# Adding the attention residual on VectorE out of PSUM instead of on TensorE with a ScalarE copy

## The chip, the cores and the metric

The kernel runs on one core of a Trainium2 chip. Its engines are TensorE (PE, with its weight loads as PEld), VectorE (DVE), ScalarE (ACT), GpSimd (POOL) and SyncE (SP, which here only issues DMAs). Each engine works through its own instruction stream in order, and semaphores order the streams against each other. The metric is the device time of one execution in microseconds (us); the time of several runs is given by its median.

## The reference

One block of a transformer with adaptive layer norms, for 16 batches of 256 tokens of 128 features:

```python
mod = (silu(c) @ wmod).reshape(16, 6, 1, -1)            # sa, ca, ga, sb, cb, gb
h = layernorm(x) * (1 + ca) + sa
q, k = relu(h Wq^T) / sqrt(8), relu(h Wk^T) / sqrt(8)   # 16 heads of 8
v, u = h Wv^T, silu(h Wu^T)
out = q @ (k^T v)                                       # per head, no softmax
x2 = x + ga * ((srms_norm(out) * u) Wo^T)               # the residual that the change moves
h = layernorm(x2) * (1 + cb) + sb
p = softmax(h @ gate_w); e = argmax(p)                  # one of 8 experts for each token
return x2 + gb * p[e] * (gelu(h @ w1[e] + b1[e]) @ w2[e] + b2[e])
```

All tensors are float32.

## The kernel before

The program has two stages. The first does everything up to the routing, batch by batch; the second works through 39 tiles of 128 tokens that were sorted by expert (`transpose_rows`, `up`, `down` on TensorE, `rows_T` and `hidden` on ScalarE, `weights` and `tile` on VectorE, `scatter` on GpSimd).

The first stage is a software pipeline, written out by hand for each engine as a function `turn(t)`. In turn t, step n of the pipeline is at batch t - n (`t.live(n)` says whether there is such a batch), so that up to nine batches are in flight. There are 24 turns, 0 to 23. Turns 8 to 15 are the ones in which every step is live; they run as two passes of a hardware loop of four turns each, all others are written out. The order of the lines in an engine's `turn` is the order of its instructions; no scheduler changes it.

The steps that matter here, with the lines of the profile:

- Step 2: ScalarE normalises x into `xn` (L568), TensorE transposes it (L1051), ScalarE scales it into `hT` (L585), TensorE makes k, v, u and q (L1082, L1108, L1109).
- Step 3: ScalarE copies k, v, q and tanh u out of PSUM (L574 to L577); TensorE makes kv (L1059) and the attention (L1103); ScalarE reads it twice, as `sq` (L620) and `att_sb` (L621); VectorE makes `silu_u` (L786).
- Step 4: GpSimd makes `gain` (L483) from `inv` and `silu_u`, VectorE `gated` (L864), TensorE transposes it (L1130).
- Step 5: ScalarE copies `gatedT` (L581). TensorE multiplies x by the identity into `proj_ps` (L1070) and adds the output projection onto it (L1073). ScalarE copies the sum out of PSUM into `x2_sb` (L611) and signals `x2_done`. VectorE takes its statistics (`bn_stats`, L844 and L855, `bn_aggr`, L869), and SP stores it to HBM (L355). In the profile x2_sb reads as "x_sb", since numbers in names are left out.
- Step 7: ScalarE normalises x2 into `xn2` (L590, "xn" in the profile), TensorE transposes it (L1087), ScalarE scales it into `h2T` (L615), TensorE makes the router's logits (L1119).
- Step 8: VectorE runs the router: `top`, `logit_d`, `score`, `best`, `onehot`; TensorE counts ranks from `onehot` (L1093 to L1097); VectorE makes `place` (L832, L835), the running `ends` (L836, `next_row`), and the row numbers (L859); GpSimd scatters the tokens to the expert's rows with indirect DMAs (L509).

The inverse roots of both layer norms and of the attention norm of a turn are one chain of eight VectorE instructions (`root`, L720 to L734) on a common tile `nrm`; it ends in `inv` (L734), and with `mean_var` gives `shift` (L852). The ScalarE instructions L568 and L590 of the next turn use `inv` and `shift`: at the start of its turn ScalarE waits for `shift_done`.

The second stage begins with a fetch of the first expert tile (SP, L377). It is issued in turn 21 behind the waits for the scatters of the first 12 batches, of which the last is issued in turn 19, and behind that turn's own DMA of gate rows (L361), which waits for the same scatter.

Of the kernel before, what the change touches and what calls it, by code (L numbers as in the profile page):

```python
# [23 lines left out]
ALU = mybir.AluOpType  # L24
ACT = mybir.ActivationFunctionType
# [5 lines left out]
T = SEQ // P  # L31
# [13 lines left out]
RING = 4  # L45
# [72 lines left out]
def adaln_block(nc, x, Wq, Wk, Wv, Wu, Wo, gate_w, w1, b1, w2, b2, c, wmod, out):  # L118
# [5 lines left out]
    with ctx:  # L124
        def sb(name, shape, dt=F32):
            return ctx.enter_context(nc.sbuf_tensor(name, shape, dt))

        def sem(name):
            return ctx.enter_context(nc.semaphore(name))
# [5 lines left out]
        ident = sb("ident", [P, P])  # L135
# [35 lines left out]
        wo_gate = sb("wo_gate", [P, BATCHES, D])  # L171

        x_sb = sb("x_sb", [P, BATCHES, T, D])
# [22 lines left out]
        x2_sb = sb("x2_sb", [P, RING, T, D])  # L196
# [22 lines left out]
        start = sb("start", [P, EXPERTS])  # L219
# [34 lines left out]
        proj_ps = ps[:, 6, 0:SEQ]  # L254
# [36 lines left out]
        wo_done, proj_ready, x2_done = sem("wo_done"), sem("proj_ready"), sem("x2_done")  # L291
        x2_stored = [sem(f"x2_stored{s}") for s in range(RING)]
# [234 lines left out]
        def _(sc):  # L527
# [33 lines left out]
            def turn(t):  # L561
# [3 lines left out]
                if t.live(2):  # L565
                    b, s = t.b(2), t.slot(2)
# [4 lines left out]
                if t.live(3):  # L571
                    b, s = t.b(3), t.slot(3)
# [5 lines left out]
                if t.live(5):  # L578
                    b, s = t.b(5), t.slot(5)
                    sc.wait_ge(gatedT_ready, b + 1)  # L580
                    nc.scalar.activation(gatedT[:, s % PAIR, :], gatedT_ps, ACT.Copy).then_inc(gatedT_done, 1)  # L581
                if t.live(2):
                    b, s = t.b(2), t.slot(2)
# [3 lines left out]
                if t.live(7):  # L587
                    b, s = t.b(7), t.slot(7)
# [9 lines left out]
                if t.live(8):  # L598
                    b, s = t.b(8), t.slot(8)
# [3 lines left out]
                    if not (isinstance(b, int) and b < RING):  # L603
                        sc.wait_ge(scattered[s], 16 * (T * t.lap(8) + 1))
                    nc.scalar.activation(rows[:, s, :, ROW_H:ROW_H + D], h2_ps.rearrange("p (t d) -> p t d", t=T), ACT.Copy).then_inc(h2_done, 1)
                if t.live(5):
                    b, s = t.b(5), t.slot(5)
                    sc.wait_ge(proj_ready, b + 1)
                    if not (isinstance(b, int) and b < RING):
                        sc.wait_ge(x2_stored[s], 16 * (t.lap(5) + 1))  # L610
                    nc.scalar.activation(x2_sb[:, s, :, :].rearrange("p t d -> p (t d)"), proj_ps, ACT.Copy).then_inc(x2_done, 1)  # L611
                if t.live(7):
                    b, s = t.b(7), t.slot(7)
                    sc.wait_ge(xn2T_ready, b + 1)
# [2 lines left out]
                if t.live(3):  # L617
                    b, s = t.b(3), t.slot(3)
# [3 lines left out]
                if at(t, LAST_TURN - 1):  # L622
                    rows_T(0, 0)

            turns(sc, turn)


# [17 lines left out]
        def _(dve):  # L645
# [59 lines left out]
            def turn(t):  # L705
# [134 lines left out]
                    rest(3)  # L840
                if t.live(5):

                    dve.wait_ge(x2_done, b5 + 1)
                    nc.vector.bn_stats(st2[:, 0, :], x2_sb[:, s5, 0, :])  # L844
                if t.live(8):
# [98 lines left out]
            dve.wait_ge(c_step, 1)  # L944
            nc.vector.tensor_scalar(c_silu[:, :], c_twice[:, :], 0.5, None, ALU.mult).then_inc(c_step, 1)
            turn(Turn(0))
            dve.wait_ge(mod_ready, 1)
            nc.vector.tensor_copy(modT[:, 0::2, :], modT_ps[:, 0::2, :])
            nc.vector.tensor_scalar(modT[:, 1::2, :], modT_ps[:, 1::2, :], 1.0, None, ALU.add).then_inc(mod_done, 1)
            turn(Turn(1))  # L950

            dve.wait_ge(mod_ready, 2)
# [13 lines left out]
            nc.vector.tensor_copy(next_row[:, :], region[:, :]).then_inc(place_step, 1)  # L966

            turns(dve, turn, first=2)


# [18 lines left out]
        def _(pe):  # L989
# [6 lines left out]
            for n, j in enumerate((0, 1, 3, 4)):  # L996
                last = nc.tensor.matmul(ps[:, 2, n * BATCHES:(n + 1) * BATCHES], wmod_sb[:, j * D:(j + 1) * D], c_silu[:, :],
                                        start=True, stop=True)
# [47 lines left out]
            def turn(t):  # L1046
                if t.live(2):
                    b, s = t.b(2), t.slot(2)
# [4 lines left out]
                if t.live(3):  # L1053
                    b, s = t.b(3), t.slot(3)
# [6 lines left out]
                if t.live(5):  # L1061

                    b, s = t.b(5), t.slot(5)
                    if isinstance(b, int) and b == 0:
                        pe.wait_ge(wo_done, 1)
                    else:
                        pe.wait_ge(x2_done, b)
                    if isinstance(b, int) and b == 2:
                        pe.wait_ge(wo_done, GROUPS)
                    nc.tensor.matmul(proj_ps, ident[:, :], x_sb[:, bass.ds(b, 1), :, :].rearrange("p o t d -> p (o t d)"), start=True, stop=False)  # L1070
                    pe.wait_ge(gatedT_done, b + 1)
                    for n in range(T):
                        last = nc.tensor.matmul(proj_ps[:, n * D:(n + 1) * D], gatedT[:, s % PAIR, n * P:(n + 1) * P],  # L1073
                                                wo_gate[:, bass.ds(b, 1), :].rearrange("p o d -> p (o d)"), start=False, stop=(n == T - 1))
                    last.then_inc(proj_ready, 1)
                if t.live(2):
                    b, s = t.b(2), t.slot(2)
# [5 lines left out]
                if t.live(7):  # L1083
                    b, s = t.b(7), t.slot(7)
# [4 lines left out]
                if t.live(8):  # L1089

                    b, s = t.b(8), t.slot(8)
# [6 lines left out]
                if t.live(3):  # L1098
                    b, s = t.b(3), t.slot(3)
# [5 lines left out]
                if t.live(2):  # L1105
                    b, s = t.b(2), t.slot(2)
# [3 lines left out]
                if t.live(7):  # L1110
                    b, s = t.b(7), t.slot(7)
# [14 lines left out]
                if t.live(4):  # L1126
                    b, s = t.b(4), t.slot(4)
# [14 lines left out]
            def step(j):  # L1142
# [3 lines left out]
                down(j - 1, j - 1, (j - 1) % TRI)  # L1146

            turns(pe, turn)


# [45 lines left out]
```

## Time and profile before

| what | value |
|---|---|
| time of three runs | 215.91, 216.17, 214.75 us (median 215.91) |
| time of the profiled execution | 215.3 us |
| its span, first to last instruction | 213.5 us |
| busy in the span: PE, PEld | 179.3 us (84%), 154.4 us (72%) |
| busy in the span: DVE, ACT, POOL | 134.0 us (63%), 141.2 us (66%), 120.5 us (56%) |
| steady turns of the first stage | from 40 to 95 us |
| first expert tile on TensorE | at 117.76 us |

The busy shares are means over two stages. A busy time counts an instruction from start to end, and instructions of one engine overlap: the next may start before the one ahead has ended. In rows of the timeline the first two numbers are the start and the time from the start of the first to the end of the last of the "x" instructions put together in the row.

### The profile page before, as it was taken

What the parts mean: (1) busy time and instruction counts of PE and PEld (TensorE: products, weight loads), DVE (VectorE), ACT (ScalarE), POOL (GpSimd) and SP (SyncE); (2) the same over time, 40 slices, a digit from 0 to 9 for tenths busy, and PEclk for the clock granted to TensorE, in tenths of its full rate; (3) what the DMA queues carried; (4) which work ended last, traced back from release to release, by engine and by line L of the source; (5) the groups of instructions that cost most, each with busy time, mean ns of one, the idle gap of its engine ahead of it and who ended that gap; (6) DMA issues with size and microseconds to landing.
All of it is one profiled execution on the core that took longest, in us unless ns stands there. A gap on an engine that the chain in (4) does not pass through costs nothing.

```text
span 213.5 us, 6243 instructions
## 1 busy us (share of the span) xinstructions
PE 179.3 (84%) x1345; PEld 154.4 (72%) x1346; DVE 134.0 (63%) x762; ACT 141.2 (66%) x461; POOL 120.5 (56%) x140
## 2 busy tenths in 40 slices
PE   1788968999999999997640899999999999999800
PEld 1545646887787788875430899999999999999700
DVE  1766899899999999889970347754344343434200
ACT  2336657899999999987480466657666667667400
POOL 7212663135554555556552328888778787787840
PEclk9999999999999999999965579999999999999965
DMA  5538351117982898857646532478765656434100
GB/s 169 169 87 276 124 135 44 48 49 192 154 240 70 249 169 282 214 115 108 131 112 189 149 105 56 38 122 151 133 127 89 96 100 85 51 28 37 15 0 0
DMA packets 30570, 25.14 MB, mean 118 GB/s; under 512 B 3977, under 2 KB 28113, under 8 KB 30545
## 3 DMA queue, kind: packets, MB, share of 16 engines
q1 hardware_dynamic: 22784, 17.34, 34.7%
q0 software_dynamic: 7472, 7.39, 18.1%
q8 instruction: 9, 0.15, 0.3%
q14 instruction: 17, 0.13, 0.3%
q10 hardware_dynamic: 288, 0.13, 0.2%
HBM read 15.34 MB, written 9.95 MB: 118 GB/s over the span
## 4 chain that ended last, share of the span: by engine, by line
PE 69%; DVE 11%; DMA 6%; issue 5%; ACT 3%; POOL 3%; SPq 0%; POOLq 0%; ACTq 0%
PE ps L1031 17%; PE ps L1042 16%; PE ps L1082 5%; PE ps L1059 4%; PE ps L1109 4%; DMA got<-row_table 3%; PE ps L1103 3%; PE ps L1073 3%; PE ps L1108 2%; PE ps L1070 2%; PE ps L1018 2%; PE ps L1119 2%; POOL out_dram L473 2%; DMA wmod_sb<-in_L_wmod_dram 2%; PE ps L1087 2%
## 5 line engine op out<-in xcount | busy, mean ns | idle before, releaser
L473 POOL DMA_INDIRECT out_dram<-res,dst_no x39 | 61.7, 1581 | 15.3 <-issue 13.7
L550 ACT ACTIVATE actT<-ps,b1T 128x128 f32<-128x128 f32 x156 | 44.6, 368 | 26.2 <-PE ps L1031 25.8
L509 POOL DMA_INDIRECT row_table<-rows,row_no x32 | 31.9, 995 | 35.8 <-DVE row_no L859 28.9
L1031 PE MATMUL ps<-tT,w_tile 128*128 128x128 f32 x312 | 43.3, 284 | 0.1
L1042 PE MATMUL ps<-w_sb,actT 128*128 x312 | 42.5, 280 | 0.5 <-DVE res L937 0.5
L1031 PEld LDWEIGHTS ps<-tT,w_tile 128*128 128x128 f32 x312 | 39.7, 200 | 0.8 <-issue 0.6
L1042 PEld LDWEIGHTS ps<-w_sb,actT 128*128 128x128 f32 x312 | 38.6, 195 | 1.0 <-issue 0.7
L927 DVE COPY w_tile<-w_sb 128x512 f32 x36 | 16.0, 444 | 16.4 <-issue 12.6
L483 POOL TENSOR_TENSOR gain<-silu_u,inv 128x256 f32<-128x256 f32 x16 | 10.1, 629 | 24.5 <-DVE inv L734 24.5
L935 DVE TENSOR_TENSOR dst_no<-got,skip 128x1 uint32<-128x1 f32 x39 | 6.2, 159 | 24.6 <-PE ps L1044 22.9
L1018 PE MATMUL ps<-ident,got 128*128 128x128 f32 x39 | 11.4, 292 | 6.5 <-DMA got<-row_table 6.5
L568 ACT ACTIVATE xn<-x_sb,shift,inv 128x128 f32<-128x128 f32 (+1 forms) x32 | 14.0, 490 | 2.8 <-DVE shift L852 2.7
L1119 PEld LDWEIGHTS ps<-gate_sb,h2T 128*128 128x128 f32 x64 | 10.1, 207 | 7.4 <-ACT h2T L615 4.5
L590 ACT ACTIVATE xn<-x_sb,shift,inv 128x128 f32<-128x128 f32 x32 | 14.4, 518 | 1.3 <-DVE shift L852 1.1
L1082 PE MATMUL ps<-wkvuT,hT 128*128 128x384 f32 x32 | 14.2, 528 | 1.2 <-ACT hT L585 1.0
L615 ACT ACTIVATE h2T<-ps,modT 128x256 f32<-128x256 f32 x16 | 9.1, 567 | 8.0 <-PE ps L1087 7.7
L1109 PE MATMUL ps<-wkvuT,hT 128*128 128x384 f32 x32 | 13.6, 509 | 0.0
L937 DVE SCALAR_TENSOR_TENSOR res<-ps,got 128x128 f32<-128x128 f32 x39 | 13.4, 344 | 0.0
L543 ACT ACTIVATE tT<-ps 128x128 f32<-128x128 f32 x39 | 11.3, 290 | 2.5 <-PE ps L1018 2.5
L1119 PE MATMUL ps<-gate_sb,h2T 128*128 128x8 f32 x64 | 9.3, 254 | 4.1 <-DVE ends L836 3.2
L1059 PE MATMUL ps<-v_sb,k_sb 128*128 128x128 f32 x64 | 11.4, 302 | 0.6 <-ACT v_sb L575 0.3
L1103 PE MATMUL ps<-kv_sb,qT 128*128 128x128 f32 x64 | 10.8, 291 | 0.8 <-DVE kv_sb L808 0.8
(178 smaller groups left out, 404.9 us busy)
## 6 DMA issues: line engine op xcount, KB each, us to landing
got<-row_table SPq DMA_DIRECT2D x39, 129.0 KB, 2.3
w_sb<-in_L_ffn_w_dram SPq DMA_DIRECT2D x16, 256.0 KB, 7.3
out_dram<-x_sb SPq DMA_DIRECT2D x16, 128.0 KB, 4.7
rows<-mod_rows SPq DMA_DIRECT2D x16, 128.0 KB, 6.8
row_table<-got POOLq DMA_DIRECT2D x4, 258.0 KB, 3.7
gateB<-mod_rows SPq DMA_DIRECT2D x4, 256.0 KB, 4.7
x_sb<-in_L_attn_x_dram SPq DMA_DIRECT2D x1, 1024.0 KB, 8.2
out_dram<-res,dst_no POOLq DMA_INDIRECT x39, 3.3
```

The lines of the kernel that those rows point to most:

```text
L473: nc.gpsimd.indirect_dma_start(out=out_rows, out_offset=bass.IndirectOffsetOnAxis(ap=dst_no[:, s:s + 1], axis=0), in_=res[:, s, :], in_off ...
L509: nc.gpsimd.indirect_dma_start(out=table, out_offset=bass.IndirectOffsetOnAxis(ap=row_no[:, s, n:n + 1], axis=0), in_=rows[:, s, n, :].bit ...
L550: last = nc.scalar.activation(actT[:, s, ch * P:(ch + 1) * P], hid_ps[:, k % PAIR, ch * P:(ch + 1) * P], ACT.Gelu, bias=b1T[:, bass.ds(e * ...
L927: nc.vector.tensor_copy(w1_tile[:, s, :], w1_sb[:, bass.ds(e * FF, FF)]).then_inc(w1_done, 1)
L1018: nc.tensor.transpose(tT_ps, got[:, k, ROW_H:ROW_H + D], ident[:, :]).then_inc(tT_ready, 1)
L1031: last = nc.tensor.matmul(hid_ps[:, k % PAIR, ch * P:(ch + 1) * P], w1_tile[:, s, ch * P:(ch + 1) * P], tT[:, s, :], start=True, stop=True)
L1042: nc.tensor.matmul(y, actT[:, s, ch * P:(ch + 1) * P], w2_sb[:, bass.ds(e * FF + ch * D, D)], start=(ch == 0), stop=False)
L1059: last = nc.tensor.matmul(kv_ps, k_sb[:, s % PAIR, n, :], v_sb[:, s % PAIR, n, :], start=(n == 0), stop=(n == T - 1))
L1082: nc.tensor.matmul(kvu_ps[:, 0, :], hT[:, s % PAIR, 0:P], wkvuT[:, :], start=True, stop=True)
L1103: last = nc.tensor.matmul(att_ps[:, n * D:(n + 1) * D], qT[:, s % PAIR, n * P:(n + 1) * P], kv_sb[:, s % PAIR, :], start=True, stop=True)
L1109: nc.tensor.matmul(kvu_ps[:, 1, :], hT[:, s % PAIR, P:2 * P], wkvuT[:, :], start=True, stop=True).then_inc(kvu_ready, 1)
L1119: last = nc.tensor.matmul(logit_ps[:, n, :], h2T[:, s % PAIR, n * P:(n + 1) * P], gate_sb[:, :], start=True, stop=True)
```

## The change

VectorE adds x to the projection as it reads it out of PSUM, and writes the sum into `x2_sb`. TensorE's identity product (L1070) goes, so that the projection's matmuls start their sums themselves, and ScalarE's copy (L611) goes. The signal `x2_done` is now VectorE's own, and VectorE takes over the two waits that ScalarE had: for the projection and, from the fifth batch on, for the store of the batch that had the slot before. VectorE's add stands ahead of its first `bn_stats` of step 5.

```diff
@@ scalar, turn @@
-                if t.live(5):
-                    b, s = t.b(5), t.slot(5)
-                    sc.wait_ge(proj_ready, b + 1)
-                    if not (isinstance(b, int) and b < RING):
-                        sc.wait_ge(x2_stored[s], 16 * (t.lap(5) + 1))
-                    nc.scalar.activation(x2_sb[:, s, :, :].rearrange("p t d -> p (t d)"), proj_ps, ACT.Copy).then_inc(x2_done, 1)
@@ vector, turn @@
                 if t.live(5):
 
+                    dve.wait_ge(proj_ready, b5 + 1)
+                    if not (isinstance(b5, int) and b5 < RING):
+                        dve.wait_ge(x2_stored[s5], 16 * (t.lap(5) + 1))
+                    nc.vector.tensor_tensor(x2_sb[:, s5, :, :].rearrange("p t d -> p (t d)"), proj_ps,
+                                            x_sb[:, bass.ds(b5, 1), :, :].rearrange("p o t d -> p (o t d)"), ALU.add).then_inc(x2_done, 1)
                     dve.wait_ge(x2_done, b5 + 1)
                     nc.vector.bn_stats(st2[:, 0, :], x2_sb[:, s5, 0, :])
@@ tensor, turn @@
-                    nc.tensor.matmul(proj_ps, ident[:, :], x_sb[:, bass.ds(b, 1), :, :].rearrange("p o t d -> p (o t d)"), start=True, stop=False)
                     pe.wait_ge(gatedT_done, b + 1)
                     for n in range(T):
                         last = nc.tensor.matmul(proj_ps[:, n * D:(n + 1) * D], gatedT[:, s % PAIR, n * P:(n + 1) * P],
-                                                wo_gate[:, bass.ds(b, 1), :].rearrange("p o d -> p (o d)"), start=False, stop=(n == T - 1))
+                                                wo_gate[:, bass.ds(b, 1), :].rearrange("p o d -> p (o d)"), start=True, stop=True)
```

On VectorE, in a turn of the loop, between the router's `place` and `shift`, before:

```order
182 L832 TENSOR_TENSOR place<-ps,ends 128x16
183 L835 TENSOR_TENSOR place<-place,onehot 128x16
184 L836 TENSOR_TENSOR ends<-ends,ps 128x8
185 L843 REGISTER_ALU
186 L844 BN_STATS st<-x_sb 128x6
187 L847 ISA
188 L849 RECIPROCAL rows<-psum_w 128x2
189 L851 REGISTER_ALU
190 L852 SCALAR_TENSOR_TENSOR shift<-mean_var,inv 128x4
```

and in the changed kernel, where line numbers are some six lower:

```order
185 L826 TENSOR_TENSOR place<-ps,ends 128x16
186 L829 TENSOR_TENSOR place<-place,onehot 128x16
187 L830 TENSOR_TENSOR ends<-ends,ps 128x8
188 L837 REGISTER_ALU
189 L839 ISA
190 L840 ISA
191 L840 TENSOR_TENSOR x_sb<-ps,x_sb 128x256
192 L843 BN_STATS st<-x_sb 128x6
193 L846 ISA
194 L848 RECIPROCAL rows<-psum_w 128x2
195 L850 REGISTER_ALU
196 L851 SCALAR_TENSOR_TENSOR shift<-mean_var,inv 128x4
```

The add of 256 elements stands between `ends` and `bn_stats`, and so ahead of `shift`, too.

On TensorE, in the same turn of the loop, from kv to the transposes of xn2, before:

```order
59 L1059 MATMUL ps<-v_sb,k_sb 128x128 x2
60 L1067 REGISTER_ALU
61 L1070 ISA
62 L1070 MATMUL ps<-x_sb,ident 128x256
63 L1071 REGISTER_ALU
64 L1073 ISA
65 L1073 MATMUL ps<-wo_gate,gatedT 128x128 x2
66 L1078 REGISTER_ALU
67 L1082 MATMUL ps<-wkvuT,hT 128x384
68 L1085 ISA
69 L1087 MATMUL ps<-ident,xn 128x128 x2
```

and in the changed kernel:

```order
56 L1058 MATMUL ps<-v_sb,k_sb 128x128 x2
57 L1066 REGISTER_ALU
58 L1069 REGISTER_ALU
59 L1071 ISA
60 L1071 MATMUL ps<-wo_gate,gatedT 128x128 x2
61 L1076 REGISTER_ALU
62 L1080 MATMUL ps<-wkvuT,hT 128x384
63 L1083 ISA
64 L1085 MATMUL ps<-ident,xn 128x128 x2
```

The identity product is gone from its place ahead of the projection; the transposes of xn2 and what follows them keep their order.

## Rows read from the trace of the kernel before

**Rows 1.** Busy time by engine in two stretches: busy us (x instructions), then granted clock, DMA share, GB/s.

```profile
40.00:60.00 20.00, 19.99 (x146) 16.07 (x146) 18.34 (x127) 19.84 (x63) 8.72 (x14) 1.00 0.61 129
95.00:105.00 10.00, 8.06 (x61) 5.80 (x59) 9.78 (x70) 6.81 (x23) 6.21 (x10) 1.00 0.73 112
```

**Rows 2.** Chain of work that ended last, a piece of a steady turn: start, us, what.

```profile
73.91 0.62 PE ps L1059 x4
74.53 0.43 PE ps L1070 x2
```

**Rows 3.** Waits between 42 and 95 us: total us, times, longest.

```profile
PEld ps L1087 <- ACT xn L590: 3.5, 9, 0.4
DVE place L832 <- PE ps L1097: 1.8, 8, 0.3
```

**Rows 4.** Timeline of ScalarE in turn 14 and the start of the next: start, us, engine, line.

```profile
72.34 0.87 ACT L568 ACTIVATE xn<-x_sb,shift,inv 128x128 f32 x2
...
74.88 0.92 ACT L590 ACTIVATE xn<-x_sb,shift,inv 128x128 f32<-128x128 f32 x2
...
76.02 0.43 ACT L611 ACTIVATE x_sb<-ps 128x256 f32<-128x256 f32 x1
...
77.00 0.39 ACT L620 ACTIVATE sq<-ps 128x256 f32<-128x256 f32 x1
...
77.54 0.49 ACT L568 ACTIVATE xn<-x_sb,shift,inv 128x128 f32 x1
```

**Rows 5.** Timeline of TensorE in the same turn.

```profile
75.92 0.38 PE L1087 MATMUL ps<-ident,xn 128*128 128x128 f32 x2
...
76.24 0.17 PE L1097 MATMUL ps<-onehot,ones 128*128 128x8 bf16 x1
```

**Rows 6.** Timeline of VectorE in the same turn.

```profile
74.34 0.42 DVE L786 SCALAR_TENSOR_TENSOR silu_u<-tanh_u,ps 128x256 f32<-128x256 f32 x1
74.68 0.22 DVE L727 SCALAR_TENSOR_TENSOR guess<-err,guess 128x36 f32<-128x36 f32 x1
...
76.03 0.20 DVE L734 SCALAR_TENSOR_TENSOR inv<-err,guess 128x36 f32<-128x36 f32 x1
76.44 0.17 DVE L832 TENSOR_TENSOR place<-ps,ends 128x16 f32<-128x16 f32 x1 [0.22 <-PE ps L1097]
76.65 0.32 DVE L835 TENSOR_TENSOR place<-place,onehot 128x16 f32<-128x16 f32 x1
...
76.97 0.28 DVE L844 BATCH_NORM_STATS2 st<-x_sb 128x6 f32<-128x128 f32 x1
...
77.23 0.14 DVE L852 SCALAR_TENSOR_TENSOR shift<-mean_var,inv 128x4 f32<-128x4 f32 x1
```

**Rows 7.** Timeline of VectorE: `place` of turns 8 and 17, nine turns apart.

```profile
44.73 0.17 DVE L832 TENSOR_TENSOR place<-ps,ends 128x16 f32<-128x16 f32 x1 [0.26 <-PE ps L1097]
...
92.02 0.17 DVE L832 TENSOR_TENSOR place<-ps,ends 128x16 f32<-128x16 f32 x1 [0.23 <-PE ps L1097]
```

**Rows 8.** Timelines: `shift` of turn 7 on VectorE, first ScalarE work of turn 8.

```profile
39.62 0.14 DVE L852 SCALAR_TENSOR_TENSOR shift<-mean_var,inv 128x4 f32<-128x4 f32 x1
...
40.56 0.88 ACT L568 ACTIVATE xn<-x_sb,shift,inv 128x128 f32 x2
```

**Rows 9.** Timelines of VectorE and GpSimd in turn 19.

```profile
101.45 0.54 DVE L852 SCALAR_TENSOR_TENSOR shift<-mean_var,inv 128x4 f32<-128x4 f32 x1
...
102.11 0.14 DVE L859 TENSOR_REDUCE row_no<-place 128x2 uint32<-128x16 f32 x1
...
101.31 0.65 POOL L483 TENSOR_TENSOR gain<-silu_u,inv 128x256 f32<-128x256 f32 x1
```

**Rows 10.** Timelines of SP from turn 20, and TensorE's first expert tile.

```profile
105.00 0.34 SPq L355 DMA_DIRECT2D out_dram<-x_sb  x1
106.04 3.70 SPq L361 DMA_DIRECT2D rows<-mod_rows  x2
...
117.76 0.45 PE L1018 MATMUL ps<-ident,got 128*128 128x128 f32 x1 [6.46 <-DMA got<-row_table]
```

## The prediction

> **What bounds the kernel now.** I read the busy shares by stretch first. Between 40 and 60 us TensorE is busy for 19.99 of 20 us, ScalarE for 19.84 and VectorE for 18.34 [rows 1]: three engines are nearly full, so the shares don't say which one sets the turn. The chain that ended last names TensorE alone for the whole of a steady turn, with the identity product in it for 0.43 us [rows 2]. It would be wrong to stop there, because a chain that follows a busy engine back never leaves it. The waits do better: TensorE's weight load for the transposes of xn2 waits for ScalarE nine times in some ten turns, and VectorE's `place` waits for the last rank matmul [rows 3]. So I followed the engines by time through turn 14.
>
> ScalarE starts `xn` at 72.34 us and works without a gap until xn2 ends, at 74.88 + 0.92 = 75.80 [rows 4]: 3.46 us. TensorE starts its transposes 0.12 us later, and the last rank matmul ends at 76.24 + 0.17 = 76.41 [rows 5]. From the end of xn2, two paths lead to ScalarE's next `xn` at 77.54:
>
> - over the attention matmuls, just behind the ranks in TensorE's order, to ScalarE's `sq` at 77.00 and `att_sb`, and so to `xn`: 1.20 + 0.54 us. With the 3.46 us that is 5.20 us, and 77.54 - 72.34 is 5.20. This ring sets the turn.
> - over VectorE: `place` at 76.44, `shift` at 77.23, ended at 77.37 [rows 6]. `xn` may start 0.03 us behind that (as `place` stands 0.03 us behind the last rank matmul), at 77.40. This ring has 0.14 us to spare.
>
> Neither ring contains the identity product (it lies before the transposes of xn2, which wait for ScalarE) or ScalarE's copy at 76.02 (it lies between xn2 and `sq`, where ScalarE awaits TensorE).
>
> **The change part by part.** *Identity product out.* 0.43 us of TensorE a turn. TensorE then reaches the transposes of xn2 earlier and waits longer for ScalarE: nothing in a steady turn. The cover is the 3.46 us of ScalarE; without it the price would be a gain of 0.43 us a turn at most. *Copy out.* ScalarE's start-to-start for it is some 0.26 us; `sq` still waits for the attention: nothing in a steady turn.
>
> *Add in.* The trace has no such instruction. The nearest row is `silu_u`: VectorE, 256 elements, one input from PSUM and one from SBUF, 0.42 us long, with the next instruction 0.34 us behind its start [rows 6]. `bn_stats` needs the result, so it starts after the end: `place` shows that gap, with 0.17 us and the dependent instruction 0.21 us behind, or 0.04 us. The add thus costs between 0.34 us (if nothing waited) and 0.46 us; I take 0.46, since `bn_stats` does wait. Queued behind the add on VectorE are `shift`, for which ScalarE's `xn` and xn2 wait, `row_no`, for which GpSimd's scatters wait, and `gated`. The added waits themselves cost nothing: the projection ended before the transposes of xn2 began, and the store is four turns old.
>
> The Trainium skill bears on the 0.04 us: "VectorE: DVE Perf Modes", section "The DRAIN you can't avoid", says that the next operation starts only when the pipe is empty and that a semaphore after each costs nothing extra. By that the add would cost its 0.42 us, and the sum below would be about 0.4 us smaller; rows 6, where `guess` starts before `silu_u` has ended, and the dependent `place` after its input's end, decide for 0.46.
>
> *The new turn.* The ring over VectorE becomes 3.46 + (76.44 - 75.80) + (77.37 - 76.44) + 0.46 + 0.03 = 5.52 us, against 5.20: `xn` comes 0.46 - 0.14 = 0.32 us later in each turn, and everything follows.
>
> *Turns 8 to 17.* Now `place` goes from 44.73 to 92.02 in nine turns [rows 7]: 47.29 us, 5.25 a turn, the loop's crossing between turns 11 and 12 being longer since TensorE is late there. In the new turn TensorE has 0.43 + 0.32 us to spare, which covers the crossing, so I take nine times 5.52 = 49.68: 2.39 us more. *Before them*, in turns 5 to 7, VectorE waits for `gain` behind `bn_stats`, which covers the add nearly whole, and the path runs over TensorE: turn 8 may start earlier. `shift` of turn 7 ends at 39.62 + 0.14 [rows 8], with the add at 40.22, so that `xn` can start at 40.25 instead of 40.56: 0.31 us gained. Sum at `place` of turn 17: +2.08 us.
>
> *Turns 17 to 19.* ScalarE has no `xn` any more and VectorE works without waits, so an add costs its 0.46 us where nothing absorbs it: in turns 17 and 18 twice 0.46. In turn 19, `shift` lasts 0.54 us instead of 0.14: it ends with GpSimd's `gain` at 101.96 [rows 9]. With the add ahead of it, it would start about when `gain` ends: of 0.46 us some 0.07 are left. So `row_no` of turn 19 comes 2.08 + 0.92 + 0.07 = 3.07 us later.
>
> *To the end.* That `row_no` frees the scatter of batch 11, the last one that the first fetch awaits. TensorE sat idle for 6.46 us before the first tile at 117.76 [rows 10], so what the later turns lose doesn't count. The second stage has none of the changed instructions and moves by 3.07 us as a whole. Against the profiled execution's 215.3 us that gives 218.4 us. This execution is 0.6 us below the median of 215.91, which would make it 219.0; I take the middle, **218.7 us**.
>
> **The rivals.** *Not slower: TensorE is the bound, and the ring is not closed.* If the transposes of xn2 are set by the matmul ahead of them (they start 0.12 us after xn2 ends, and TensorE is busy right up to them), ranks and `place` come up to 0.43 us earlier, and `shift` is as early as now in spite of the add. The turn is then what VectorE itself needs: 5.20 us, less the wait before `place` (it starts 0.41 us behind `inv`, of which the wait shown is 0.22; I bound it at 0.31), plus 0.34 to 0.46: 5.23 to 5.35, or down to 5.1 if small waits for tanh and probs vanish too. At 5.15, nine turns take 46.35 us, 0.94 less; with -0.31 and +0.99 that is -0.3 us: 215.0 to 215.6. For it: TensorE's share and the chain. Against it: nine waits for ScalarE [rows 3]. Chance 0.20. VectorE's own need keeps even this from being a large gain.
>
> *Slower still: SP's queue.* `x2_done` comes about 1 us later within the turn (the copy starts at 76.02, the add would at 76.97). SP issues the store at 105.00, then gate rows at 106.04 and, within the same row, about 3.3 us later [rows 10], and only then the fetch. If the transfers ahead of the fetch bunch up by that delay, the fetch lands up to 1.0 us later: 219.4 to 219.7. Against it: the second gate transfer waits for the scatter anyway, long after the store. Chance 0.12.
>
> *The clock.* TensorE would be busy for about 0.80 of a turn. Between 95 and 105 us it is busy for 8.06 of 10 us, at a granted clock of 1.00 [rows 1], so I expect 1.00, which is 2.4 GHz. At 1.2 GHz its 5.20 - 0.43 = 4.77 us of work would double, to 9.5 us a turn: some 36 us more, about 252 us, decided as soon as the granted clock falls in the loop. Chance 0.02. (The Trainium skill, "Perfetto Trace Analysis", section "Matmul Optimizations", says that TensorE scales power with its utilization and that matmuls should go back to back. By that rule this would be the outcome of thinning TensorE's work; the row at a busy share of 0.81 speaks against it here.)
>
> *Not as said:* VectorE's add might be held while GpSimd works on SBUF, as L835 is (0.32 us for 16 elements, to the end of `gain`) [rows 6]. It stands behind L835, which has waited for that end already, so only turn 19 could show it, with 0.4 us more; that lies inside the range.
>
> **How the numbers follow.** The ring over VectorE: 0.60. TensorE-bound: 0.20. SP's queue: 0.12. Clock: 0.02. Something I don't see: 0.06. A measurement of this kernel can tell about 1%, 2.2 us. The ring's own sum runs from +1.7 us (add at 0.34 us) to +4.2 us (add at 0.46 with 0.1 us more in each of eleven turns for register instructions): 216.9 to 220.1. It lies under 2.2 us in about a sixth of its cases. So slower by over 1%: 0.50 + 0.12 + 0.04 = 0.66; within 1%: 0.10 + 0.18 = 0.28; faster: 0.06. The range takes in the ring, SP's queue and the upper half of the TensorE-bound case: 215.6 to 220.4 us.
>
> **What would show it.** Right: in a loop turn, ScalarE's `xn` waits about 0.3 us for `shift`, which it does not do now; TensorE's weight load for L1087's successor waits some 0.7 us or more for xn2; VectorE is without a gap of 0.2 us except before `place`; the add lasts 0.41 to 0.43 us; turns take 5.5 us, and the first tile starts near 120.8 us. Wrong: turns of 5.2 us or less with `place` no later, an add far from 0.42 us, a first tile that moves by another amount than `row_no` of turn 19, or a granted clock below 1.00 in the loop. The weakest step is the count of turns in which the ring binds, then the crossing of the loop, whose cover is only inferred.

## The result and the profile after

The changed kernel takes 219.25 us in the median (218.54 to 220.63), the kernel before 215.33 us beside it on the same chip: a ratio of 1.0204, 95% interval 1.0149 to 1.0259. The ratios here and below are taken over the fast runs, and are not quotients of medians. Forecast were 218.7 us and a range of 215.6 to 220.4. The profiled execution took 219.78 us, its span is 218.0 us.

Busy time by stretch, columns as in [rows 1]. Between 40 and 60 us ScalarE is busy for 2.56 us less, in part because the turns are longer, TensorE is no longer full, and VectorE is as busy as it was:

```profile
40.00:60.00 20.00, 19.08 (x135) 14.68 (x133) 18.42 (x123) 17.28 (x52) 7.29 (x13) 1.00 0.49 94
95.00:105.00 10.00, 8.26 (x60) 6.25 (x60) 9.28 (x62) 7.48 (x24) 5.16 (x9) 0.97 0.67 117
```

The chain that ended last, where [rows 2] had TensorE alone, now runs round through all three engines; a turn from ScalarE's `gatedT` to its next `xn`:

```profile
78.10 0.28 ACT gatedT L581
...
78.62 0.71 PE ps L1071 x4
79.33 0.65 PE ps L1080 x2
...
80.84 0.34 DVE x_sb L840
...
82.15 0.48 ACT xn L568
```

The waits between 42 and 95 us (total, times, longest):

```profile
PEld ps L1071 <- issue: 3.9, 9, 0.5
ACT xn L568 <- DVE shift L851: 2.3, 8, 0.6
PEld ps L1085 <- ACT xn L590: 2.5, 8, 0.4
DVE place L826 <- PE ps L1095: 2.4, 8, 0.3
```

[Rows 3] had the third and the fourth line. The second is new, and the first, of the projection's weight load, was a quarter as long in the kernel before:

```profile
PEld ps L1073 <- issue: 1.0, 6, 0.2
```

Turn 14, as in [rows 4]: ScalarE's `xn`, xn2, `sq` and the next `xn`, which now waits for `shift`:

```profile
76.14 0.88 ACT L568 ACTIVATE xn<-x_sb,shift,inv 128x128 f32 x2 [0.24 <-DVE shift L851]
...
78.69 0.90 ACT L590 ACTIVATE xn<-x_sb,shift,inv 128x128 f32<-128x128 f32 x2
...
80.89 0.38 ACT L614 ACTIVATE sq<-ps 128x256 f32<-128x256 f32 x1
...
81.75 0.88 ACT L568 ACTIVATE xn<-x_sb,shift,inv 128x128 f32 x2 [0.20 <-DVE shift L851]
```

VectorE in that turn, as in [rows 6], from `inv` over the add (L840) to `shift`:

```profile
79.82 0.20 DVE L728 SCALAR_TENSOR_TENSOR inv<-err,guess 128x36 f32<-128x36 f32 x1
80.34 0.17 DVE L826 TENSOR_TENSOR place<-ps,ends 128x16 f32<-128x16 f32 x1 [0.32 <-PE ps L1095]
80.55 0.21 DVE L829 TENSOR_TENSOR place<-place,onehot 128x16 f32<-128x16 f32 x1
...
80.76 0.41 DVE L840 TENSOR_TENSOR x_sb<-ps,x_sb 128x256 f32<-128x256 f32 x1
81.20 0.29 DVE L843 BATCH_NORM_STATS2 st<-x_sb 128x6 f32<-128x128 f32 x1
...
81.48 0.14 DVE L851 SCALAR_TENSOR_TENSOR shift<-mean_var,inv 128x4 f32<-128x4 f32 x1
```

and GpSimd:

```profile
80.11 0.62 POOL L483 TENSOR_TENSOR gain<-silu_u,inv 128x256 f32<-128x256 f32 x1 [0.60 <-DVE inv L728]
```

The turn of 81.75 - 76.14 = 5.61 us is `xn` to the end of xn2 (79.59), 3.45; to `place`, 0.75; to the end of `shift` (81.62), 1.28; to `xn`, 0.13. L829, the second step of `place`, ends at 80.76, 0.03 us behind the end of `gain` (80.73), as L835 did before [rows 6].

The nine turns from `place` of turn 8 to that of turn 17, and the first tile on TensorE, as in [rows 7, 10]:

```profile
45.82 0.17 DVE L826 TENSOR_TENSOR place<-ps,ends 128x16 f32<-128x16 f32 x1 [0.21 <-PE ps L1095]
...
96.93 0.17 DVE L826 TENSOR_TENSOR place<-ps,ends 128x16 f32<-128x16 f32 x1 [0.23 <-PE ps L1095]
```

```profile
122.85 0.45 PE L1017 MATMUL ps<-ident,got 128*128 128x128 f32 x1 [4.38 <-DMA got<-row_table]
```

Single executions differ by as much as the change does, so each kernel was profiled again, the kernel before in three executions, the changed one in two. Stretch by stretch, in us:

| stretch | before | after | mean difference | forecast |
|---|---|---|---|---|
| start to `place` of turn 8 | 44.73, 45.14, 46.43 | 45.82, 45.28 | +0.12 | -0.31 |
| `place` of turn 8 to 17 | 47.29, 47.27, 47.27 | 51.11, 51.15 | +3.85 | +2.39 |
| `place` of 17 to `row_no` of 19 | 10.09, 10.09, 10.09 | 11.35, 11.35 | +1.26 | +0.99 |
| `row_no` of 19 to first tile | 15.65, 14.74, 15.40 | 14.57, 14.67 | -0.64 | 0 |
| first tile to the end | 95.8, 97.0, 96.0 | 95.2, 95.3 | -1.0 | 0 |
| span | 213.5, 214.2, 215.2 | 218.0, 217.7 | +3.6 | +3.07 |

The two stretches in the middle repeat to 0.04 us. All that this kernel scatters lies ahead of them and behind them.

### The profile page after: what moved, and what is told of

The parts are those of the page before. It is cut to its first block, busy times and chain, and to the rows that moved or that the text cites. A ratio compares the mean times of both kernels' runs of the same rounds, so it can differ in the third digit from the quotient of the medians.

```text
span 218.0 us, 6192 instructions
## 1 busy us (share of the span) xinstructions
PE 179.0 (82%) x1313; PEld 151.3 (69%) x1314; DVE 140.3 (64%) x778; ACT 137.4 (63%) x445; POOL 120.3 (55%) x140
## 3 DMA queue, kind: packets, MB, share of 16 engines
HBM read 15.34 MB, written 9.95 MB: 116 GB/s over the span
## 4 chain that ended last, share of the span: by engine, by line
PE 45%; DVE 16%; DMA 10%; ACT 10%; issue 10%; POOL 3%; DVEq 1%; SPq 1%; POOLq 0%; ACTq 0%
PE ps L1030 13%; PE ps L1041 12%; PE ps L1080 4%; PE ps L1071 4%; DMA out_dram<-res,dst_no 4%; ACT xn L568 3%; DMA got<-row_table 3%; DVE x_sb L840 2%; DMA row_table<-rows,row_no 2%; DMA wmod_sb<-in_L_wmod_dram 2%; PE ps L1017 2%; POOL out_dram L473 2%; PE ps L1085 2%; ACT tanh_u L577 1%; ACT gatedT L581 1%
## 5 line engine op out<-in xcount | busy, mean ns | idle before, releaser
L1030 PE MATMUL ps<-tT,w_tile 128*128 128x128 f32 x312 | 42.7, 282 | 0.3 <-DVE w_tile L926 0.2
L1041 PE MATMUL ps<-w_sb,actT 128*128 x312 | 41.9, 278 | 0.6 <-DVE res L936 0.5
L1030 PEld LDWEIGHTS ps<-tT,w_tile 128*128 128x128 f32 x312 | 39.2, 198 | 1.2 <-issue 0.7
L1041 PEld LDWEIGHTS ps<-w_sb,actT 128*128 128x128 f32 x312 | 37.9, 192 | 1.1 <-issue 1.1
L1117 PEld LDWEIGHTS ps<-gate_sb,h2T 128*128 128x128 f32 x64 | 10.9, 224 | 7.2 <-ACT h2T L609 4.3
L1080 PE MATMUL ps<-wkvuT,hT 128*128 128x384 f32 x32 | 14.3, 529 | 1.9 <-ACT hT L585 1.3
L1071 PE MATMUL ps<-wo_gate,gatedT 128*128 128x128 f32 (+1 forms) x64 | 12.1, 317 | 4.1 <-ACT gatedT L581 3.9
L1071 PEld LDWEIGHTS ps<-wo_gate,gatedT 128*128 128x128 f32 x64 | 9.2, 207 | 7.0 <-issue 6.8
L1117 PE MATMUL ps<-gate_sb,h2T 128*128 128x8 f32 x64 | 10.1, 268 | 3.9 <-DVE ends L830 3.9
```

The lines of the kernel that those rows point to most:

```text
L1030: last = nc.tensor.matmul(hid_ps[:, k % PAIR, ch * P:(ch + 1) * P], w1_tile[:, s, ch * P:(ch + 1) * P], tT[:, s, :], start=True, stop=True)
L1041: nc.tensor.matmul(y, actT[:, s, ch * P:(ch + 1) * P], w2_sb[:, bass.ds(e * FF + ch * D, D)], start=(ch == 0), stop=False)
L1080: nc.tensor.matmul(kvu_ps[:, 0, :], hT[:, s % PAIR, 0:P], wkvuT[:, :], start=True, stop=True)
L1117: last = nc.tensor.matmul(logit_ps[:, n, :], h2T[:, s % PAIR, n * P:(n + 1) * P], gate_sb[:, :], start=True, stop=True)
```

## The experiments

Two executions more, of the kernel before and of the changed one, gave the second values of the table above (215.97 and 219.5 us):

> The kernel before, unchanged, for a second profile: which stretches repeat from one execution to the next. Turns of 5.19 to 5.2 us with the longer ones at the same places, `place` of turns 8 to 17 over 47.3 us within 0.1. The stretch from row_no of turn 19 to the first expert tile on TensorE was 15.6 us here and 12.4 to 15.0 in the experiments: if it hangs on the landing of DMAs and not on the program, it differs by more than 0.5 us in the second profile. The start of turn 5 may differ by up to 1 us.

> The changed kernel, unchanged, for a second profile. `place` of turns 8 to 17 over 51.1 us within 0.2, ScalarE's xn waiting for `shift` in the same turns. The start of turn 5, which was 1.2 us later than in the kernel before although nothing of the change runs before it, should come out differently if it is chance; the stretch from row_no of turn 19 to the first tile was 14.5 us and may differ by 1 us or more.

Theory A: the add lengthens the turn because it stands ahead of `shift`, on the ring over VectorE; what was removed was on no ring. Theory B: VectorE's whole work, with the add in it, sets the turn, wherever the add stands. Theory C: the removal pays on TensorE, and the add hides it.

| kernel | ratio to before (95%) | steady turn | nine turns | `place` 17 to `row_no` 19 | to first tile |
|---|---|---|---|---|---|
| spare add | 1.0117 (1.0072 to 1.0163) | 5.62 | 50.79 | 10.55 | 13.84 |
| identity kept | 1.0162 (1.0114 to 1.0211) | 5.61 | 51.11 | 10.54 | 15.04 |
| identity out alone | 0.9891 (0.9840 to 0.9942) | 5.30 | 47.68 | 10.09 | 12.46 |
| add behind `shift` | 1.0091 (1.0043 to 1.0139) | 5.46 | 49.55 | 11.53 | 12.50 |
| add in the gap | 1.0031 (1.0005 to 1.0058) | 5.30 | 48.41, 48.36 | 9.93 | 13.32, 13.53 |
| gap, identity kept | 1.0097 (1.0058 to 1.0135) | 5.19 | 47.47, 47.53, 47.49 | 9.92 to 9.95 | 14.15 to 15.77 |

**The add alone.** The kernel before, with TensorE's product and ScalarE's copy as they were, and a spare add on VectorE at the place of the change.

```diff
                     dve.wait_ge(x2_done, b5 + 1)
+                    nc.vector.tensor_tensor(spare[:, :], proj_ps, x_sb[...], ALU.add).then_inc(spare_done, 1)
+                    dve.wait_ge(spare_done, b5 + 1)
                     nc.vector.bn_stats(st2[:, 0, :], x2_sb[:, s5, 0, :])
...
+                        pe.wait_ge(spare_done, b)
                     nc.tensor.matmul(proj_ps, ident[:, :], x_sb[...], start=True, stop=False)
```

> The kernel before, untouched but for a spare add on VectorE at the place of the change's add (proj_ps plus x into a tile that nothing reads, with bn_stats waiting for it). TensorE and ScalarE keep their work. Theory A: the ring over VectorE is as in the changed kernel, but for TensorE's part (0.64 instead of 0.75 us from the end of xn2 to `place`): turn 5.5 us, `place` of turns 8 to 17 over 49.5 to 50.5 us, time 217.5 to 218.8. Theory C (most of the loss comes from TensorE, whose first weight load of the projection is no longer covered by the identity product): `place` over 47.3 to 48 us, time as the kernel before within 0.5 us.

The turn is 5.62 us, as long as with the whole change. Its waits, and VectorE's timeline round one add:

```profile
ACT xn L570 <- DVE shift L857: 3.0, 9, 0.6
```

```profile
85.69 0.41 DVE L846 TENSOR_TENSOR spare<-ps,x_sb 128x256 f32<-128x256 f32 x1
86.14 0.29 DVE L849 BATCH_NORM_STATS2 st<-x_sb 128x6 f32<-128x128 f32 x1
...
86.41 0.14 DVE L857 SCALAR_TENSOR_TENSOR shift<-mean_var,inv 128x4 f32<-128x4 f32 x1
```

The wait for `shift` that the change brought comes with the add and nothing else.

**The identity product kept.** The changed kernel, but TensorE still adds x; VectorE only copies.

```diff
-                    nc.vector.tensor_tensor(x2_sb[...], proj_ps, x_sb[...], ALU.add).then_inc(x2_done, 1)
+                    nc.vector.tensor_copy(x2_sb[...], proj_ps).then_inc(x2_done, 1)
...
+                    nc.tensor.matmul(proj_ps, ident[:, :], x_sb[...], start=True, stop=False)
```

> The changed kernel with the identity product kept on TensorE: proj_ps holds x plus the projection, and VectorE copies it to x2_sb where the changed kernel adds. Theory A with the part of C that the trace shows (0.11 us a turn between the end of xn2 and `place`): turn 5.5 us, `place` of turns 8 to 17 over 49.5 to 50.5 us against 51.1, time about 1 us under the changed kernel's, 218 to 218.5. Theory A alone (TensorE's work off the path): as the changed kernel, 219.2. Theory C alone: back to the kernel before, 215.5 to 216.

The nine turns take 51.11 us, to the hundredth what the changed kernel takes (the copy lasts 0.41 us like the add). In the loop the removed product is worth nothing while the ring over VectorE binds. Theory C falls there. The expected 5.5 us did not come, although `place` is earlier: 0.65 us behind xn2, not 0.75. VectorE in a steady turn:

```profile
79.48 0.32 DVE L829 TENSOR_TENSOR place<-place,onehot 128x16 f32<-128x16 f32 x1
```

L829 is held to the end of `gain`, which runs from 79.14 to 79.76, and ends 1.18 us behind xn2 (78.62); in the changed kernel that is 80.76 - 79.59 = 1.17 us. So what the ring waits for between xn2 and the add is not the ranks (in the changed kernel they come just in time) but `gain`, which starts 0.09 us behind `inv`; and ahead of `inv` VectorE sums `probs` of ScalarE, 0.03 us behind their end.

**The identity product out alone.** The kernel before without the product; the residual is left out of x2, and so the tokens go to other experts. Its stages can be read, its total says little of the change.

```diff
-                    nc.tensor.matmul(proj_ps, ident[:, :], x_sb[...], start=True, stop=False)
...
-                                                wo_gate[...], start=False, stop=(n == T - 1))
+                                                wo_gate[...], start=True, stop=True)
```

> The kernel before with the identity product taken out and nothing put in its place: ScalarE copies the bare projection, so the residual x is left out of x2. Theory A alone: no change, `place` of turns 8 to 17 over 47.3 us. With the exposed projection (C): the turn is 5.3 us and `place` spans about 48.2 us, so that taking 0.43 us of work a turn off TensorE makes the kernel 0.5 to 1 us slower. If TensorE were the bound (the rival of the prediction): turn 5.0 us or less, span under 46 us, time 213 us or less.

The turn is 5.30 us where it was 5.20: it got longer, and the nine turns with it, by 0.4 us. The whole time was expected to grow by 0.5 to 1 us and fell, because the way to the first tile, with other tokens in the tiles, is 2.3 to 3.2 us shorter; why was not tested. The longer turn comes from the projection. From the end of `gatedT` on ScalarE to the weight load and to the transposes of xn2, in the two kernels with the add in the gap (below), first the one without the identity product, then the one with it. Timelines of ScalarE and TensorE:

```profile
76.56 0.40 ACT L581 ACTIVATE gatedT<-ps 128x256 f32<-128x256 f32 x1
...
77.20 0.52 PEld L1071 LDWEIGHTS ps<-wo_gate,gatedT 128*128 128x128 f32 x4 [0.50 <-issue]
...
78.40 0.38 PE L1085 MATMUL ps<-ident,xn 128*128 128x128 f32 x2
```

```profile
74.53 0.40 ACT L581 ACTIVATE gatedT<-ps 128x256 f32<-128x256 f32 x1
...
75.07 0.52 PEld L1071 LDWEIGHTS ps<-wo_gate,gatedT 128*128 128x128 f32 x4 [0.16 <-issue]
...
76.27 0.38 PE L1085 MATMUL ps<-ident,xn 128*128 128x128 f32 x2
```

From the load to the transposes it is 1.20 us in both. But the load starts 77.20 - 76.96 = 0.24 us behind `gatedT` where TensorE's weight loads had paused for 0.50 us, and 75.07 - 74.93 = 0.14 us where the identity product left a pause of 0.16 us. The product was cover worth 0.10 us a turn. In the kernel before, the transposes at 75.92 [rows 5] also stand 1.20 us behind this load:

```profile
74.72 0.52 PEld L1073 LDWEIGHTS ps<-wo_gate,gatedT 128*128 128x128 f32 x4 [0.17 <-issue]
```

so there, too, they follow the projection, and with it `gatedT`.

**The add behind `shift`.** The changed kernel, with the add and the first `bn_stats` moved down.

```diff
 place, ends
-add, bn_stats(0)
 shift
+add, bn_stats(0)
 bn_stats(1), row_no, gated
```

> The changed kernel, with VectorE's add and its first bn_stats moved behind `shift`, so that the amount of work on every engine is the changed kernel's. Theory A (the add costs because it stands ahead of `shift`, for which ScalarE's next `xn` waits): `xn` stops waiting for `shift`, and the turn falls from 5.6 to about 5.3 us, which is what the path over TensorE needs (xn to gatedT 2.23, projection 0.25 + 0.55, kvu 0.64, transposes of xn2 to sq 1.08, sq to xn 0.54). `place` of turns 8 to 17 then spans 47.5 to 48.6 us instead of 51.1, and the time is 216 to 217.5 us. Theory B (VectorE is full, and any 0.46 us more of work on it lengthens the turn wherever it stands): the turn stays at 5.6 us, the span at 51, the time at 219.

The turn falls to 5.46 us, between the two expectations. ScalarE's wait for `shift` is gone, as A has it, but the turn stops short of 5.3. VectorE now hardly waits before `place` (0.4 us in all between 42 and 95 us), and another stall takes its place; VectorE, then GpSimd:

```profile
83.86 0.20 DVE L728 SCALAR_TENSOR_TENSOR inv<-err,guess 128x36 f32<-128x36 f32 x1
84.06 0.17 DVE L826 TENSOR_TENSOR place<-ps,ends 128x16 f32<-128x16 f32 x1
84.27 0.53 DVE L829 TENSOR_TENSOR place<-place,onehot 128x16 f32<-128x16 f32 x1
...
84.87 0.14 DVE L842 SCALAR_TENSOR_TENSOR shift<-mean_var,inv 128x4 f32<-128x4 f32 x1
84.93 0.41 DVE L849 TENSOR_TENSOR x_sb<-ps,x_sb 128x256 f32<-128x256 f32 x1
```

```profile
84.15 0.63 POOL L483 TENSOR_TENSOR gain<-silu_u,inv 128x256 f32<-128x256 f32 x1 [0.45 <-DVE inv L728]
```

L829 lasts 0.53 us for 16 elements, to about the end of `gain` at 84.78. VectorE's sum of `probs`, 0.03 us behind ScalarE's `probs` in the changed kernel, starts 0.49 us behind them here, so VectorE is late by its own queue. I read this as VectorE's own work plus the hold being the bound: B's mechanism, once the add is off A's ring.

**The add in the gap.** Add and first `bn_stats` moved up instead, between `inv` and `place`, where VectorE waits for the ranks.

```diff
 inv
+add, bn_stats(0)
 place, ends
-add, bn_stats(0)
 shift
```

> The changed kernel with the add and the first bn_stats moved up, behind `inv` and ahead of `place`: there VectorE waits 0.4 us for the ranks, and behind `place` it is held to the end of GpSimd's `gain`; neither the add nor bn_stats, with one SBUF input each, should be held. Refined theory (the add costs on the ring over `shift`, and where it is off the ring, VectorE's own work with the hold is the next bound, as the 5.46 us turn of the run with the add behind `shift` shows): `place` starts about 0.8 us behind `inv`, L829 lasts 0.17 to 0.2 us instead of 0.3 to 0.5, `shift` ends about 1.35 us behind `inv` as in the kernel before, and the turn falls to the 5.3 us that the run without the identity product had: `place` of turns 8 to 17 over 47.5 to 48.5 us, time within 1 us of the kernel before. If VectorE's work alone counts, wherever it stands: turn 5.4 us or more, span 49 us or more, time 1 to 2 us above the kernel before.

The turn is 5.30 us, as with the identity product out alone, and the ratio 1.0031: what is left of the cost in a steady turn is the lost cover. VectorE and GpSimd there:

```profile
78.63 0.42 DVE L827 TENSOR_TENSOR x_sb<-ps,x_sb 128x256 f32<-128x256 f32 x1
79.09 0.29 DVE L830 BATCH_NORM_STATS2 st<-x_sb 128x6 f32<-128x128 f32 x1
79.30 0.15 DVE L835 TENSOR_TENSOR place<-ps,ends 128x16 f32<-128x16 f32 x1
79.49 0.18 DVE L838 TENSOR_TENSOR place<-place,onehot 128x16 f32<-128x16 f32 x1
```

```profile
78.69 0.62 POOL L483 TENSOR_TENSOR gain<-silu_u,inv 128x256 f32<-128x256 f32 x1 [0.64 <-DVE inv L728]
```

The add runs beside `gain` and is not held, while L838 comes after its end and lasts 0.18 us. So the place of the add also takes VectorE out of the hold.

**The same with the identity product kept**, VectorE copying.

> As the run with the add in the gap, but TensorE keeps the identity product and VectorE copies instead of adding. If the identity product covers the projection's first weight load, as the run without it had it (5.30 against 5.20 us a turn), the turn is 5.2 us: `place` of turns 8 to 17 over 46.9 to 47.6 us, 0.5 to 1 us less than without the product, and the time is the kernel before's within 0.7 us. If the product's removal costs nothing, both runs have the same turn.

The steady turn is 5.17 to 5.20 us, that of the kernel before, so the cover comes back. Yet the ratio is 1.0097. To see where, this kernel was profiled twice more, and the one with the add in the gap and the kernel before again:

> The kernel with the add's place ahead of `place` and the identity product kept, profiled once more. In its first profile the turns were as short as before (5.19 us) and its execution took 213.77 us, the lowest of its seven; their median was 215.66. A (the lengthening of the other executions lies behind the loop): `place` of turns 8 to 17 again takes 47.3 to 47.7 us, and the 1 to 2 us come between `row_no` of turn 19 and the first tile, or behind it. B (the loop itself takes longer in most executions): `place` of turns 8 to 17 takes 48.5 us or more.

> The same kernel a third time, with the same two expectations: 47.3 to 47.7 us for the nine turns by A, 48.5 us or more by B.

> The kernel with the add in the gap ahead of `place` and no identity product, profiled once more. If its steady turn is set by VectorE, as the first profile has it (5.29 to 5.31 us, 48.41 us for the nine turns), both repeat within 0.1 us; the stretch up to `place` of turn 8 (46.70 us in the first profile, 44.73 and 45.14 us in two profiles of the kernel before) may come out up to 1.5 us earlier if that was chance.

> The kernel before once more, to see by how much each stretch differs between executions of one kernel: nine turns of 47.2 to 47.4 us, `place` of turn 8 at 44.7 to 45.2 us, and 14.7 to 15.7 us from `row_no` of turn 19 to the first tile.

The executions of this kernel took 213.77, 215.33 and 218.81 us, and the nine turns 47.47, 47.53 and 47.49: A's expectation. What differs is the start (`place` of turn 8 at 45.23, 45.55, 47.51), the way to the first tile (14.15, 15.28, 15.77) and the rest (95.2, 95.2, 96.3). In the nine turns it loses 0.2 us to the kernel before, behind them it gains 0.15; why its median is 1% higher stays open. With the add in the gap both stretches repeat (48.36 us, turn of 5.30), and the late start does too (46.34 us), while the kernel before started at 46.43 us in its third execution, outside what was expected of it: whether a start belongs to a kernel can't be told from these.

**The end of the loop.** In the two kernels above that keep the identity product and have the add ahead of `shift`, `place` of 17 to `row_no` of 19 takes 10.54 and 10.55 us, in the changed kernel 11.35. TensorE's projection of turn 19 in the changed kernel, then in the one that keeps the product:

```profile
104.81 1.19 PE L1071 MATMUL ps<-wo_gate,gatedT 128*128 128x128 f32 x4 [0.62 <-ACT gatedT L581]
```

```profile
103.84 0.71 PE L1071 MATMUL ps<-wo_gate,gatedT 128*128 128x128 f32 x4
```

and the granted clock (third number from the right) of 100 to 104 and 105 to 108 us in the same two:

```profile
100.00:104.00 4.00, 3.09 (x24) 2.28 (x23) 3.90 (x27) 2.50 (x8) 2.29 (x4) 1.00 0.47 110
105.00:108.00 3.00, 2.03 (x14) 1.91 (x14) 2.52 (x16) 1.37 (x5) 2.05 (x4) 0.50 0.79 54
```

```profile
100.00:104.00 4.00, 3.21 (x23) 2.19 (x23) 3.86 (x28) 2.23 (x8) 2.30 (x4) 1.00 0.62 125
105.00:108.00 3.00, 1.87 (x16) 1.17 (x13) 2.90 (x22) 0.90 (x3) 1.82 (x4) 1.00 0.96 124
```

Between the loop and the second stage the clock falls to 1.2 GHz in every kernel, but not at the same point. In all six profiles without the identity product it has fallen 1.2 to 3.9 us before `row_no` of turn 19, in all eight with it it falls 1.4 to 6.7 us after that. In turn 19 of the changed kernel the ranks come late, and the next view shows what follows on VectorE:

```profile
106.58 0.17 DVE L826 TENSOR_TENSOR place<-ps,ends 128x16 f32<-128x16 f32 x1 [0.38 <-PE ps L1095]
106.79 0.51 DVE L829 TENSOR_TENSOR place<-place,onehot 128x16 f32<-128x16 f32 x1
...
107.30 0.41 DVE L840 TENSOR_TENSOR x_sb<-ps,x_sb 128x256 f32<-128x256 f32 x1
...
108.02 0.14 DVE L851 SCALAR_TENSOR_TENSOR shift<-mean_var,inv 128x4 f32<-128x4 f32 x1
...
108.28 0.15 DVE L858 TENSOR_REDUCE row_no<-place 128x2 uint32<-128x16 f32 x1
```

The hold by `gain`, which before fell on `shift` [rows 9], now falls on L829, ahead of the add, so the add is not absorbed in it. This order makes the 0.81 us: `gain` of turn 19 starts 9.70 us behind `place` of 17 in the changed kernel and 9.69 us with the product kept, but L829 starts at 9.87 in the one and is held, and at 9.39 in the other, where it is over before `gain` starts. How late the ranks are counts for no more than that: in the second profile of the changed kernel the projection still takes 0.68 us and `place` is 0.22 us late instead of 0.48, and `row_no` comes at 11.35 again.

That the missing product brings the fall forward is shown by the fourteen profiles, and by the pair that differs in nothing else: 101.4 us with the product out alone, 108.4 to 109.9 in the kernel before. That the clock makes the ranks late is read from these rows, since no run changed the clock alone, and the lost cover of 0.10 us may be in it, too. By itself the earlier fall need not cost anything: with the product out alone and with the add in the gap it comes 1.6 to 2.4 us ahead of `row_no`, and this stretch is as long (10.09 and 9.93 us) as in their counterparts with the product (10.09 and 9.92 to 9.95).

## Why the prediction came out

The mechanism was right in the main and is shown: the add alone makes the turn, moving it into the gap undoes most of that, and taking out the identity product and the copy brings nothing while the ring over VectorE binds. The add lasts 0.41 to 0.42 us, with `bn_stats` 0.44 to 0.46 us behind its start, as taken. By its own steps, these missed:

- *The new turn.* 5.61 us, not 5.52. The mis-sized term is `shift` to `xn`: 0.13 us, not the 0.03 taken from `place`. Two other terms were off and cancel: xn2 to `place` 0.75 instead of 0.64 (the lost cover), and `place` to the end of `shift` 1.28 instead of 1.39, because L829 is held to the same end of `gain` and begins later (0.21 us long instead of 0.32). In nine turns the 0.09 us make 0.8.
- *The path from xn2 to the add.* The ring was drawn over the transposes, the ranks and `place`. The kernel with the product kept shows that its ranks have 0.1 us to spare: the ring runs over `probs`, `inv` and `gain`, to whose end L829 is held. The sum came near because it was taken from rows that had the hold in them.
- *The crossing of the loop.* Taken as covered; it was not. Turns 8 to 9, 11 to 12 and 12 to 13 take 5.82, 5.82 and 5.97 us, and the nine turns exceed nine steady ones by 0.62 us (before, 0.49). 0.81 + 0.62 = 1.43 us is what 51.11 exceeds 49.68 by.
- *The identity product costs nothing.* True while VectorE's ring binds; its removal costs 0.10 us a turn where ScalarE's ring binds. The forecast had only a gain of up to 0.43 us as the other end. It had the transposes of xn2 wait for ScalarE's xn2, and as a sign of being right that wait growing to 0.7 us; in steady turns it fell from 0.38 to 0.28 us. What waits longer is the projection's load (3.9 us in all, 1.0 before), for `gatedT`.
- *Turn 7 to 8, -0.31 us.* It did not come: from VectorE's first work of step 5 in turn 5 (the statistics before, the add after) to `place` of turn 8 it is 15.86 us before and 15.80 us after. TensorE's L1080 of turn 7 starts as late as before, with 0.18 us idle behind the shorter projection. By the code it waits there for VectorE's `silu_u` to free its PSUM tile, which ends at 39.49 us, and L1080 starts at 39.59 (before, 38.32 and 38.43); no run tested it.
- *Turns 17 to 19, +0.99.* +1.26 was measured, and the nearness is luck. With the product kept it is +0.45: turn 17 costs 0.35, turns 18 and 19 cost about 0.05 each, because in turn 18, too, the add falls where L835 was held before (0.58 us long). The other 0.81 us come in turn 19, where late ranks put L829, and with it the add, behind `gain`.
- *The clock rival* (0.02) did not happen in the loop, where the granted clock stays at 1.00 as forecast from [rows 1]; behind it the clock falls earlier than with the product. From 100 to 104 us TensorE had been busy for 3.09 of 4 us in the changed kernel and 3.21 in the other, both at 1.00, and from 105 to 108 us they stand at 0.50 and 1.00; [rows 1], on which the prediction leaned, did not settle that. The Trainium skill, "Perfetto Trace Analysis", section "Matmul Optimizations", says that TensorE scales power with its utilization; the traces agree in that the fall comes ahead of `row_no` of turn 19 in the six profiles without the product and behind it in the eight with it.
- *The second stage moves as a whole.* It did not: 0.64 and 1.0 us were given back. Profiles of the kernel before alone differ by 0.91 and 1.2 us in these stretches, so part of it is chance. TensorE works at 1.2 GHz for the first 7.8 to 8.2 us of that stage before and for 5.4 and 6.4 us after, which goes the same way as the 1.0 us; it is not tested.
- *TensorE-bound* (0.20) is refuted by the kernel that only drops the product: 0.43 us less of TensorE, and the turn grows. Its condition held, since the transposes follow the matmuls ahead of them, but these start behind `gatedT`, so nothing came earlier. *SP's queue* (0.12): `row_no` of 19 to the fetch takes 8.67 and 8.69 us, against 8.13 to 8.82 before; no delay.

So the total of 218.7 us is near because 2.16 us too little up to `row_no` of turn 19 (0.43 + 1.46 + 0.27) met 1.7 us too much behind it, which is luck.

The Trainium skill, "VectorE: DVE Perf Modes", section "The DRAIN you can't avoid", says that the next operation starts only when the pipe is empty and that a semaphore behind each costs nothing extra. By that, as an estimate, the add would cost its length alone, 0.41 us; from the add to `bn_stats`, which needs its result, the trace has 81.20 - 80.76 = 0.44 us, so the measurement decides for the larger price.

No version that computes the same beats the kernel before; the nearest, with the add in the gap, is at 1.0031.

## What to carry to other kernels

Before work is moved to an engine with a free share, find what stands behind the new place in its queue and is waited for by the engine that sets the turn: 0.42 us of VectorE cost 0.42 us a turn ahead of `shift`, and nothing in the gap ahead of `place` (the copy with the product kept, 5.19 us a turn). Ask of each removed instruction what it covered, even when it is on no critical path: the identity product hid 0.10 us of the start of a weight load, and with it TensorE's clock fell behind `row_no` of turn 19 and not ahead of it. And profile each kernel more than once before a stretch's difference is explained, since the same kernel's ends differ here by over a microsecond, its middle by 0.04.

## What the runs showed of the hardware

- How soon an instruction starts behind the end of what it waits for differs by engine and by what ran ahead: `xn` 0.13 us behind `shift` on ScalarE; TensorE's weight load 0.24 us behind `gatedT` after a pause of 0.50 us and 0.14 us after one of 0.16 us; VectorE's `place` 0.03 us behind the ranks, though it had waited for 0.22 us, too [rows 5, 6].
- A VectorE instruction with both inputs in SBUF is held to the end of GpSimd's `gain`: the 0.18 us of L838 become 0.53 in L829 and, in the second profile of the changed kernel, 0.76. The add with one input in PSUM is not held: in the gap it runs beside `gain` and lasts 0.42 us. The Trainium skill, "GPSIMD Engine Reference", section "1. Specifications", has the SBUF interfaces shared, with contention for instructions with two SBUF inputs; these rows agree.
